# Causal attention rewritten in 64-row halves, with a lag of 22 steps between maxima and scores

## The chip, the cores and the metric

The kernel runs on one core of a Trainium2 chip. The metric is the device time of one execution in microseconds. The engines are TensorE (matmuls, PE in the rows), VectorE (DVE), ScalarE (ACT), GpSimd (POOL) and SyncE (SP), each with its own queue of instructions and synchronised by semaphores.

## The reference

Two layers over x of shape [2, 2048, 256], fp32. The first is an RWKV block with a feed-forward part, the second a causal attention and a feed-forward part with routed attention. The change touches only the attention of the second layer, and the last lines of the store of its queries and keys. What it computes, per batch row viewed as b = 2, t = 2048, with H = 16 heads of HD = 16:

```python
q = proj(wq, bq); k = proj(wk, bk); v = proj(wv, bv)
scale = 1.0 / np.sqrt(HD)
scores = jnp.einsum('bhqd,bhkd->bhqk', q, k) * scale
mask = jnp.triu(jnp.full((t, t), NEG, jnp.float32), k=1)
attn = jax.nn.softmax(scores + mask, axis=-1)
out = jnp.einsum('bhqk,bhkd->bhqd', attn, v)
```

The queries and keys are held as three bf16 pieces each (a value, its remainder, the remainder of that), and the score is a sum of products of pieces.

## The kernel before

`phase_qkv` writes the pieces of queries and keys to DRAM (`qk`). `phase_attention` works on eight groups of four heads (index i of 4 and a of 2). A group has four query chunks c of 512 columns, taken in the order 3, 2, 1, 0, and for each chunk 4(c+1) key blocks of 128: 40 steps in a group. Buffers Q and K hold two groups (index a).

Each group passes twice. First its **maxima**: for each 128 queries and 512 keys a matmul of queries against keys into one of three PSUM banks `MX`, and a VectorE reduction to the row maximum (`maxima`, L1227 and L1332). The contraction has 96 rows: six pairs of pieces of 16 rows (`PAIRS`). In the block on the diagonal a second matmul adds a mask (L1230). After a chunk, six small VectorE operations (`piece_step`) split the negated maximum into three bf16 pieces; TensorE turns them (`turn_max`, L1239), VectorE copies them to `mrow` (`row`, L1357), and SyncE puts them as three extra rows into Q, beside three rows of ones in K. Then the **scores**, transposed (`scores_t`, L1196, 99 rows), come with the maximum already subtracted; a mask matmul (L1199) is added on the diagonal; ScalarE takes the exponential of two heads at once (L1315), from two banks of two; and TensorE multiplies by the values with a column of ones (`pv`, L1210), four heads side by side in 32 array columns each, fp32, which is two records a head. After a chunk ScalarE copies the sums (`act_out`, L1300), TensorE turns them (`turn_out`, L1247) and VectorE divides (`out`, L1366, L1368).

The order is written out by hand. The scores of one group run beside the maxima of the next, step by step in the same c and n, so there is a first group with maxima alone and a last one with scores alone. In a step TensorE's queue holds score, maxima, score, maxima, for four heads, then the values of the step before. Maxima take their diagonal block first (n 0 to 3), scores last. The work of both turns stands in the third step of a chunk. The middle groups are in a `Fori` with two groups in its body.

SyncE loads a chunk of the group after next with 12 DMAs of 64 KB (`load`, L1169) when ScalarE has signalled `qk_free`. GpSimd copies the values to `Vg`.

Of the kernel before, what the change touches and what calls it, by code (L numbers as in the profile page):

```python
# [8 lines left out]
BF16 = mybir.dt.bfloat16  # L9
# [5 lines left out]
P = 128  # L15
# [955 lines left out]
PAIRS = (0, 0, 0, 1, 1, 2), (0, 1, 2, 0, 1, 0)  # L971
KQ = len(PAIRS[0]) * DA
ROWS = KQ + 3
# [3 lines left out]
def phase_qkv(kit, S, early):  # L977
# [4 lines left out]
    with Room(nc, "qkv") as r:  # L982
# [14 lines left out]
        with nc.Block() as block:  # L997
            @block.sync
            def _(sp):
# [11 lines left out]
                for s in range(B):  # L1011
                    sp.wait_ge(stored[s], 96)

            @block.scalar
            def _(act):
                early.wait(act)
                act.wait_ge(consts, 2)
                for s in range(B):
                    act.sem_inc(stored[s], 96)
# [9 lines left out]
                def step(now, following, before):  # L1029
# [7 lines left out]
                    if now:  # L1037
                        act.wait_ge(stored[now[1]], 96)
                        act.sem_inc(stored[now[1]], -96)
                        split(now[1], 0)  # L1040
                        split(now[1], 1)
# [87 lines left out]
def phase_attention(kit, S):  # L1129
# [7 lines left out]
    ident, identb, V, qk = S["ident"], S["identb"], S["V"], S["qk"]  # L1137
    with Room(nc, "att") as r:
        Q = r.sb("Q", [P, 2, NC, GH, CH], BF16)
        K = r.sb("K", [P, 2, NC, GH, CH], BF16)  # L1140
# [4 lines left out]
        mx = r.sb("mx", [P, 2, GH * CT, NC])  # L1145
        mneg = r.sb("mneg", [P, GH * CT])
        mrest = r.sb("mrest", [P, GH * CT])
        mp = r.sb("mp", [P, 3, GH * CT], BF16)
        mrow = r.sb("mrow", [3 * GH * CT, NC, P], BF16)
# [5 lines left out]
        masks, in_q = r.sem("masks"), [[r.sem(f"in{a}{c}") for c in range(NC)] for a in range(2)]  # L1155
# [3 lines left out]
        mp_ready, mt_done, mrow_ready = r.sem("mp_ready"), r.sem("mt_done"), r.sem("mrow_ready")  # L1159
        ov_done, o_ready, tr_done = r.sem("ov_done"), r.sem("o_ready"), r.sem("tr_done")  # L1160
        vg_ready, vg_free, steps, consts = r.sem("vg_ready"), r.sem("vg_free"), r.sem("steps"), r.sem("consts")
        chunks = list(range(NC))[::-1]

        def load(sp, i, a, c):

            for t, m in ((Q, 0), (K, 1)):
                for n, x in enumerate(PAIRS[m]):
                    src = qk[m, x, bass.ds(i, 1), 64 * a:64 * a + 64, c * CH:(c + 1) * CH]
                    sp.dma_start(t[DA * n:DA * n + DA, a, c],  # L1169
                                 src.rearrange("a (h d) t -> d (a h) t", d=DA)).then_inc(in_q[a][c], 16)  # L1170

        def sp_group(sp, mxg, nxt):

            for c in chunks:
                if mxg is not None:
                    sp.wait_ge(mrow_ready, 1)
                    sp.sem_inc(mrow_ready, -1)
                    for n in range(3):
                        sp.dma_start(Q[KQ + n:KQ + n + 1, mxg[1], c].rearrange("a h (r p) -> a (h r) p", p=P),
                                     mrow[n * GH * CT:(n + 1) * GH * CT, c]  # L1180
                                     ).then_inc(m_in[c], 16)
                if nxt is not None:
                    sp.wait_ge(qk_free, 1)
                    sp.sem_inc(qk_free, -1)
                    load(sp, nxt[0], nxt[1], c)

        LAST = 2 * sum(CT * (c + 1) for c in range(NC))

        def pe_group(pe, eg, mxg, before=None, first=False):
# [3 lines left out]
            def scores_t(c, n, e, hh):  # L1193
                r0 = (n - CT * c) * P if n >= CT * c else 0
                h = 2 * (e % 2) + hh
                mm = pe.matmul(ST[:, e % 2, hh, r0:], K[0:ROWS, eg[1], n // CT, h, n % CT * P:(n % CT + 1) * P],  # L1196
                               Q[0:ROWS, eg[1], c, h, r0:], start=True, stop=(n < CT * c))
                if n >= CT * c:
                    mm = pe.matmul(ST[:, e % 2, hh, r0:r0 + P], identb[:], below[:], start=False, stop=True)  # L1199
                if hh:  # L1200
                    mm.then_inc(st_done, 1)

            def pv(c, n, e, a):

                if n == 0 and (c < NC - 1 or before is not None):
                    pe.wait_ge(o_ready, 1)
                    pe.sem_inc(o_ready, -1)
                r0 = (n - CT * c) * P if n >= CT * c else 0
                for h in range(GH):
                    mm = pe.matmul(OV[32 * h:32 * h + 32, r0:], Vg[:, a, n, h], Pr[:, (e + h // 2) % 4, h % 2, r0:],  # L1210
                                   start=(n == 0), stop=(n == CT * c + CT - 1), tile_position=(0, 32 * h),
                                   skip_group_check=True)
                if n == CT * c + CT - 1:
                    mm.then_inc(ov_done, 1)

            def maxima(c, n, h):
                rr, w = n % CT, c - n // CT
                last = n // CT == 0
                cols = (rr + 1) * P if last else CH
                if h == 0 and rr == 0 and c == NC - 1:  # L1220
                    pe.wait_ge(in_q[mxg[1]][w], 16 * 2 * len(PAIRS[0]))
                    pe.sem_inc(in_q[mxg[1]][w], -(16 * 2 * len(PAIRS[0])))
                pe.wait_ge(mx_free, 1)
                pe.sem_inc(mx_free, -1)  # L1224
                bank = MX[:, u[0] % 3]
                u[0] += 1
# [1371 lines left out]
```

## Time and profile before

| | us |
|---|---|
| Median of 3 runs (3269.05 to 3275.74) | 3275.03 |
| Span of the profiled execution, first to last instruction | 3267.9 |
| TensorE busy, of the span | 2563.5 (78%) |
| VectorE busy | 1938.9 (59%) |
| ScalarE busy | 1305.9 (40%) |
| GpSimd busy | 48.7 (1%) |

The profiled execution is known by its span; the median of the runs lies 7.1 us above it. Busy shares are of the whole program; the attention phase has to be read from its own stages. Matmuls overlap in the pipeline, so the distance between two starts, and not the duration in a row, is what one costs in a stream. A row's duration of several instructions runs from the first start to the last end.

### The profile page before, as it was taken

To read this page: it belongs to the slowest core of one execution; us is meant where nothing else is said; L and a number is where in the kernel's file an instruction comes from. 1 tells how busy PE (TensorE), PEld (TensorE's weight loads), DVE (VectorE), ACT (ScalarE), POOL (GpSimd) and SP (SyncE) were. 2 spreads that over 40 slices of the span, in tenths; PEclk is the share of its full clock that TensorE was granted. 3 is DMA by queue.
4 is the path that set the end of the run, shared out by engine and by line. 5 is a ranking of instruction groups with operands and counts; after the bars stand their busy time and mean duration, and the time that the engine had idled before them with its cause. 6 is when DMAs were issued, how large, how long until landed. Compare 5 with 4: busy or idle time off the path is not lost. (4 is left out here: it accounts for less than half of the span.)

```text
span 3267.9 us, 42926 instructions
## 1 busy us (share of the span) xinstructions
PE 2563.5 (78%) x12543; PEld 1378.2 (42%) x12543; DVE 1938.9 (59%) x4351; ACT 1305.9 (40%) x2332; POOL 48.7 (1%) x69
## 2 busy tenths in 40 slices
PE   3188459995989758999999999995368787758796
PEld 1133236663557422334334333323235554445564
DVE  6859944444122448888878877824834469972323
ACT  2134323332331440566656656672135554412212
POOL 0000000000000002000000000000000000000000
PEclk7599779997999875899999999997689998969989
DMA  2100010000000132010111011001000000000000
GB/s 82 55 0 0 0 39 14 13 13 13 1 0 1 39 117 77 11 31 21 31 31 30 22 31 38 4 2 34 0 1 1 1 1 1 1 30 0 26 0 26
DMA packets 70599, 68.16 MB, mean 21 GB/s; under 512 B 12689, under 2 KB 68241, under 8 KB 70417
## 3 DMA queue, kind: packets, MB, share of 16 engines
q1 hardware_dynamic: 70416, 65.93, 6.8%
q8 instruction: 91, 1.49, 0.2%
q14 instruction: 92, 0.75, 0.1%
HBM read 48.72 MB, written 16.78 MB: 20 GB/s over the span
## 5 line engine op out<-in xcount | busy, mean ns | idle before, releaser
L1332 DVE TENSOR_REDUCE att_mx<-att_MX 128x1 f32<-128x512 f32 (+3 forms) x1280 | 706.8, 605 | 140.1 <-DVEq L1330 134.2
L1315 ACT ACTIVATE att_Pr<-att_ST 128x1024 f32<-128x1024 f32 (+3 forms) x640 | 550.8, 894 | 334.3 <-ACTq L1314 331.9
L1227 PE MATMUL att_MX<-att_K,att_Q 96*128 96x512 bf16 (+3 forms) x1280 | 469.5, 370 | 53.8 <-PEq L1224 49.9
L1196 PE MATMUL att_ST<-att_Q,att_K 99*128 99x512 bf16 (+3 forms) x1280 | 435.3, 353 | 16.1 <-PEq L1268 14.5
L1210 PE MATMUL att_OV<-att_Pr,att_Vg 128*32 128x512 f32 (+3 forms) x2560 | 301.1, 542 | 0.1
L1196 PEld LDWEIGHTS att_ST<-att_Q,att_K 99*128 99x128 bf16 x1280 | 122.4, 98 | 283.7 <-issue 232.7
L1227 PEld LDWEIGHTS att_MX<-att_K,att_Q 96*128 96x128 bf16 x1280 | 126.6, 99 | 226.2 <-issue 177.9
L712 PE MATMUL cmx_pF<-cmx_xm,cmw_Wfk 128*128 128x512 f32 x256 | 129.3, 653 | 22.5 <-PEq L710 22.5
L922 PE MATMUL ffn_pF<-ffn_fT,ffn_w1T 128*128 128x512 f32 x256 | 117.7, 616 | 17.3 <-PEq L920 17.3
L721 PE MATMUL cmx_pO<-cmw_Wfv,cmx_kf 128*128 128x256 f32 x512 | 114.6, 380 | 7.2 <-PEq L719 7.2
L1230 PE MATMUL att_MX<-att_above,identb 128*128 128x128 bf16 x512 | 119.5, 234 | 0.0
L938 PE MATMUL ffn_pO<-ffn_w2T,ffn_g 128*128 128x256 f32 x512 | 111.7, 379 | 0.0
L961 DVE TENSOR_TENSOR ffn_o<-ffn_pO,ffn_b 128x256 f32<-128x256 f32 x32 | 13.6, 425 | 165.0 <-DVEq L960 165.0
L1199 PE MATMUL att_ST<-att_below,identb 128*128 128x128 bf16 x512 | 110.8, 220 | 0.0
L634 ACT ACTIVATE cmx_kf<-cmx_pF 128x512 f32<-128x512 f32 x64 | 38.2, 597 | 178.8 <-ACTq L633 178.8
L1890 ACT ACTIVATE lgt_Pr<-lgt_pS,lgt_mx 128x128 f32<-128x128 f32 x256 | 89.9, 377 | 46.4 <-ACTq L1888 46.4
L721 PEld LDWEIGHTS cmx_pO<-cmw_Wfv,cmx_kf 128*128 128x128 f32 x512 | 96.2, 190 | 22.3 <-issue 9.8
L487 PE MATMUL wkv_ps<-hT,wkv_Wb 128*128 (+1 forms) x192 | 102.7, 618 | 0.0
L938 PEld LDWEIGHTS ffn_pO<-ffn_w2T,ffn_g 128*128 128x128 f32 x512 | 96.8, 190 | 13.3 <-issue 0.5
L1578 PE MATMUL rts_pA<-rts_Wo,rts_aT 128*128 128x256 f32 x128 | 46.5, 542 | 63.7 <-PEq L1574 63.7
L1850 PE MATMUL lgt_pu<-lgt_xT,lgw_Wq 128*128 128x512 f32 x128 | 71.5, 712 | 27.2 <-PEq L1842 27.2
L2446 DVE TENSOR_REDUCE hvy_mx<-hvy_pu 128x1 f32<-128x512 f32 x32 | 22.1, 689 | 115.8 <-DVEq L2445 115.8
(331 smaller groups left out, 4049.9 us busy)
## 6 DMA issues: line engine op xcount, KB each, us to landing
qk_pieces<-qkv_piece SPq DMA_DIRECT2D x48, 256.0 KB, 2.8
att_Q<-qk_pieces SPq DMA_DIRECT2D x192, 64.0 KB, 2.2
att_K<-qk_pieces SPq DMA_DIRECT2D x192, 64.0 KB, 2.2
nrm_xin<-in_x SPq DMA_DIRECT2D x8, 512.0 KB, 3.8
cmx_xin<-in_x SPq DMA_DIRECT2D x8, 512.0 KB, 3.8
out<-x SPq DMA_DIRECT2D x8, 512.0 KB, 2.9
nrm_wmod<-in_L_wmod SPq DMA_DIRECT2D x2, 1536.0 KB, 10.0
ffw_w<-in_w SPq DMA_DIRECT2D x2, 1024.0 KB, 6.9
```

Source lines behind the costliest of these rows:

```text
L487: mm = pe.matmul(ps[:, n, o], W[shift][n][:, k, o * P:(o + 1) * P], hT[:, k, s, bass.ds(i * CH + 1 - shift, CH)], start=(k == shift == 0), ...
L712: mm = pe.matmul(pF[:, o % 2], Wfk[:, k, o * P:(o + 1) * P], xm[:, s, 0, k], start=(k == 0), stop=(k == KD - 1))
L721: mm = pe.matmul(pO[:, j % 2, 0:D], kf[:, k, j * P:(j + 1) * P], Wfv[:, k], start=(k == 0), stop=(k == KH - 1))
L922: mm = pe.matmul(pF[:, m % 4], w1T[:, k, m * P:(m + 1) * P], fT[:, s, k], start=(k == 0), stop=(k == KD - 1))
L938: mm = pe.matmul(pO[:, j % 2, 0:D], g[:, s, k, j * P:(j + 1) * P], w2T[:, k], start=(k == 0), stop=(k == KH - 1))
L1196: mm = pe.matmul(ST[:, e % 2, hh, r0:], K[0:ROWS, eg[1], n // CT, h, n % CT * P:(n % CT + 1) * P], Q[0:ROWS, eg[1], c, h, r0:], start=True ...
L1199: mm = pe.matmul(ST[:, e % 2, hh, r0:r0 + P], identb[:], below[:], start=False, stop=True)
L1210: mm = pe.matmul(OV[32 * h:32 * h + 32, r0:], Vg[:, a, n, h], Pr[:, (e + h // 2) % 4, h % 2, r0:], start=(n == 0), stop=(n == CT * c + CT ...
L1227: mm = pe.matmul(bank[:, 0:cols], Q[0:KQ, mxg[1], c, h, rr * P:(rr + 1) * P], K[0:KQ, mxg[1], w, h, 0:cols], start=True, stop=not last)
L1230: mm = pe.matmul(bank[:, cols - P:cols], identb[:], above[:], start=False, stop=True)
L1315: act.activation(Pr[:, e % 4, :, r0:], ST[:, e % 2, :, r0:], ACT.Exp).then_inc(p_ready, 1)
L1332: return dve.tensor_reduce(mx[:, c % 2, h * CT + rr, w:w + 1], MX[:, (u[0] - 1) % 3, 0:cols], AX.X, ALU.max)
```

## The change

- **Array halves.** Q and K get a new layout: two heads (p, half) are kept in array rows 0 to 63 and 64 to 127, with 48 rows each of three products of pieces, in two parts. Scores need both parts (part 0 with the three rows of the maximum, 51 rows), maxima only the first. Matmuls of the two halves follow one another and write different banks. Masks become matmuls of 64 rows (`pick` against `above2` and `below2`, two parts), which are filled by 12 small DMAs from ScalarE before TensorE starts.
- **Order in a step.** Maxima of two heads, all scores, maxima of the other two heads, values of the step before.
- **Banks.** Scores use four banks, one a head; ScalarE takes four exponentials of 512 columns instead of two of 1024. Maxima keep three banks.
- **Lag.** Scores of a group's step 0 stand beside maxima of its step 22, so there are 22 steps of maxima alone, 298 with both, and 22 of scores alone (and two to finish).
- **Step lists.** `keys` and `tiles` reorder the blocks of a chunk, so that most diagonal blocks of maxima and of scores share a step.
- **Pieces of the maximum.** VectorE takes the negated maximum in one reduction, GpSimd does the four operations of the split.
- **Loads.** A chunk takes 24 DMAs of half the size. The first Q chunks are issued by SyncE and the first K chunks by ScalarE. Rows of ones in K come by DMA, not by a GpSimd memset. GpSimd fills `Vg` before it makes the masks. ScalarE signals `qk_free` after each chunk's output copy, which now stands before its fourth exponential of the next chunk's first step.

The diff, cut to its core:

```diff
+    keys[3] = [*range(8), 12, 13, *range(8, 12), 14, 15]
+    keys[2] = [8, 9, 10, 11, *range(8)]
+    keys[1] = [4, 5, 6, 7, *range(4)]
+    tiles[2] = [4, 5, 0, 1, 2, 3, *range(6, 12)]
+    LAG = 22
+    MAX_TURN = {(ENDS[c] + 2) % NS: c for c in range(NC)}
+    OUT_TURN = {(ENDS[c] + LAG + 2) % NS: c for c in range(NC)}
...
-        Q = r.sb("Q", [P, 2, NC, GH, CH], BF16)
+        Q = r.sb("Q", [P, 2, 2, NC, 2, CH], BF16)
-        Pr = r.sb("Pr", [P, 4, 2, CH])
+        Pr = r.sb("Pr", [P, 2, GH, CH])
-        ST = r.ps("ST", [P, 2, 2, CH])
+        ST = r.ps("ST", [P, 4, CH])
+        PIECES = ((0, 1, 0), (0, 1, 2)), ((1, 0, 0), (2, 1, 0))
...
+            renew(3)
+            if old is not None:
+                max_rows(sp, old[1], 0)
+            renew(2)
+            max_rows(sp, g[1], 3)
+            renew(1)
+            renew(0)
+            max_rows(sp, g[1], 2)
+            max_rows(sp, g[1], 1)
...
+            def maxima(c, n, p):
...
+                for half in range(2):
+                    k = slice(64 * half, 64 * half + MAIN)
+                    pe.wait_ge(mx_free, 1)
+                    pe.sem_inc(mx_free, -1)
+                    mm = pe.matmul(MX[:, (u[0] + half) % 3, 0:cols], Q[k, 0, mxg[1], c, p, rr * P:(rr + 1) * P],
+                                   K[k, 0, mxg[1], w, p, 0:cols], start=True, stop=(w < c))
...
+            def scores_t(eg, e, p):
...
+                for part in range(2):
+                    for half in range(2):
+                        if part == 0 and not (first and e == 0 and eg is mxg):
+                            pe.wait_ge(p_ready, 1)
+                            pe.sem_inc(p_ready, -1)
+                        k = slice(64 * half, 64 * half + MAIN + (3 if part == 0 else 0))
+                        mm = pe.matmul(ST[:, 2 * p + half, r0:], K[k, part, eg[1], n // CT, p, n % CT * P:(n % CT + 1) * P],
+                                       Q[k, part, eg[1], c, p, r0:], start=(part == 0), stop=(part == 1 and not diag))
...
+            for j in range(NS if mxg is not None else LAG + 2):
...
+                    maxima(*MSTEPS[j], 0)
...
+                    for p in range(2):
+                        scores_t(eg, e, p)
+                if mxg is not None:
+                    maxima(*MSTEPS[j], 1)
...
+                    pv(eg, e)
...
+                for p in range(2):
+                    for half in range(2):
                         act.wait_ge(st_done, 1)
                         act.sem_inc(st_done, -1)
...
+                        act.activation(Pr[:, e % 2, 2 * half + p, r0:], ST[:, 2 * p + half, r0:], ACT.Exp).then_inc(p_ready, 1)
+                        if e == HEADS_AT[c] and (p, half) == (1, 0) and not (first and e == 0):
+                            act_out(act, (c + 1) % NC)
...
+            def pieces():
+                pool.wait_ge(mneg_ready, 1)
...
+            pieces()
+            if fresh is not None:
+                pool.wait_ge(vg_free, 1)
+                pool.sem_inc(vg_free, -1)
+                pool_vg(pool, fresh[0], fresh[1])
+            for _ in range(NC - 1):
+                pieces()
...
+                pe.wait_ge(halves_in, 192)
```

## Rows read from the trace of the kernel before

**Rows 1.** Busy time of each engine in the stages before, in, and after attention:

```profile
core 0: us, PE busy (x) PEld busy (x) DVE busy (x) ACT busy (x) POOL busy (x), PEclk, DMA share, GB/s
1231.50:1321.60 90.10, 84.41 (x227) 20.03 (x227) 87.06 (x181) 0.00 (x0) 13.64 (x10) 0.52 0.24 61
1321.60:2141.50 819.90, 794.25 (x5508) 312.52 (x5508) 658.12 (x1452) 497.60 (x589) 8.57 (x24) 0.99 0.10 25
2141.50:2227.20 85.70, 77.66 (x571) 23.42 (x569) 5.65 (x32) 69.42 (x85) 0.00 (x0) 1.00 0.00 1
```

**Rows 2.** Value matmuls (L1210) in stretches of one group, 320 each:

```profile
1443.20:1558.20 115.00, 37.50 (x320) 6.29 (x320) 1.00 0.12 30
1558.20:1679.40 121.20, 37.73 (x320) 6.34 (x320) 0.97 0.12 31
...
2144.00:2227.20 83.20, 37.50 (x320) 6.32 (x320) 1.00 0.00 1
```

**Rows 3.** Timeline of one full step; start us, us, engine line, what:

```profile
1500.95 0.38 PE L1227 MATMUL att_MX<-att_K,att_Q 96*128 96x512 bf16 x1
...
1501.17 0.38 PE L1196 MATMUL att_ST<-att_Q,att_K 99*128 99x512 bf16 x1
...
1501.48 2.49 DVE L1332 TENSOR_REDUCE att_mx<-att_MX 128x1 f32<-128x512 f32 x4 [0.41 <-DVEq L1330]
...
1502.32 0.38 PE L1227 MATMUL att_MX<-att_K,att_Q 96*128 96x512 bf16 x1
...
1502.62 1.07 PE L1210 MATMUL att_OV<-att_Pr,att_Vg 128*32 128x512 f32 x8
...
1503.62 0.39 PE L1196 MATMUL att_ST<-att_Q,att_K 99*128 99x512 bf16 x1
```

**Rows 4.** Maxima alone, timeline of VectorE; then windows at the two stages' starts:

```profile
1275.87 8.45 DVE L1332 TENSOR_REDUCE att_mx<-att_MX 128x1 f32<-128x512 f32 x14
...
1321.60:1328.50 6.90, 5.74 (x24) 3.04 (x24) 3.16 (x14) 4.32 (x5) 0.00 (x0) 0.50 0.01 2
...
1231.50:1238.50 7.00, 6.57 (x33) 2.63 (x33) 6.05 (x15) 0.00 (x0) 7.00 (x1) 0.56 0.66 143
```

**Rows 5.** Timeline of TensorE in the light attention phase, 64-row halves:

```profile
2756.74 1.16 PE L1880 MATMUL lgt_pS<-hT 64*128 64x128 f32 x16
```

**Rows 6.** Timeline of a diagonal step with scores alone:

```profile
2213.88 1.08 ACT L1315 ACTIVATE att_Pr<-att_ST 128x512 f32<-128x512 f32 x2 [0.37 <-ACTq L1314]
...
2214.07 0.85 PE L1210 MATMUL att_OV<-att_Pr,att_Vg 128*32 128x384 f32 x8
...
2214.86 0.23 PE L1196 MATMUL att_ST<-att_Q,att_K 99*128 99x128 bf16 x1
...
2214.93 0.22 PE L1199 MATMUL att_ST<-att_below,identb 128*128 128x128 bf16 x1
```

**Rows 7.** Timeline of a step with both turns:

```profile
1665.82 0.66 PE L1247 MATMUL att_MX<-ident,att_O 128*128 128x128 f32 x4
...
1666.32 0.22 PE L1196 MATMUL att_ST<-att_Q,att_K 99*128 99x128 bf16 x1
...
1666.62 0.26 DVE L1366 RECIPROCAL att_rden<-att_MX 128x16 f32<-128x16 f32 x1 [0.37 <-DVEq L1363]
...
1667.66 2.48 DVE L1332 TENSOR_REDUCE att_mx<-att_MX 128x1 f32<-128x512 f32 x4
```

**Rows 8.** Timelines of SyncE's DMA issue and of GpSimd; DMA row of the page:

```profile
1223.84 2.69 SPq L1169 DMA_DIRECT2D att_Q<-qk_pieces  x6
...
1668.39 4.95 SPq L1169 DMA_DIRECT2D att_Q<-qk_pieces  x6
...
1238.95 3.51 POOL L1433 MEMSET att_Vg<- 128x4096 f32 x1
1242.94 2.79 POOL L1442 COPY att_Vg<-hT 128x256 f32 x8 [0.48 <-POOLq L1439]
...
att_Q<-qk_pieces SPq DMA_DIRECT2D x192, 64.0 KB, 2.2
```

More of the change, by code:

```diff
@@ L1184, in sp_group @@
                     sp.sem_inc(qk_free, -1)
[L1185 to L1205, printed above, removed]
+                    load(sp, fresh[0], fresh[1], c)
@@ L1401, in dve_group @@
-            if u[0] % 3 and mxg is not None:
-                dve.sem_inc(mx_free, -u[0] % 3)
-            if mxg is None:
-                out(0, eg)
-        N2 = 2 * B
+            u = [0 if first else AT]
+            for j in range(NS if mxg is not None else LAG + 2):
+                if mxg is not None:
+                    c, n = MSTEPS[j]
+                    for p in range(2):
+                        for half in range(2):
+                            last = maxima(c, n, p, half)
+                            if not (j == ENDS[c] and p == half == 1):
+                                last.then_inc(mx_free, 1)
+                    if j == ENDS[c]:
+                        ch.link(last)
+                        dve.sem_inc(mx_free, 1)
+                        dve.tensor_reduce(mneg[:].rearrange("p s x -> p (s x)"),
+                                          mx[:, c % 2, :, :, :, 0:c + 1].rearrange("p s h r w -> p (s h r) w"),
+                                          AX.X, ALU.max, negate=True).then_inc(mneg_ready, 1)
+                t_max, t_out = turns_at(j, mxg, old)
+                if t_max is not None:
+                    row(t_max)
+                if t_out is not None:
+                    out(t_out, mxg if t_out == NC - 1 else old)
@@ L1428, in _ @@
                                    pattern=[[1, P]], channel_multiplier=-1).then_inc(masks, 1)
[L1430 to L1443 removed]
+                for a in range(2):
+                    pool.drain()
+                    pool_vg(pool, 0, a)
@@ L1452, in _ @@
-                act_group(act, False, True, True)
-                act_group(act, False, True, False, last=True)
+                load(act, 0, 0, NC - 1, (1,))
+                act.wait_ge(masks, 2)
+                act.wait_ge(S["identb_ready"], 1)
+                for full, split in ((above, above2), (below, below2), (identb, pick)):
+                    for half in range(2):
+                        for part in range(2):
+                            act.dma_start(split[64 * half:64 * half + 64, part],
+                                          full[64 * part:64 * part + 64]).then_inc(halves_in, 16)
@@ L1455, in _ @@
+                for c in range(NC - 1)[::-1]:
+                    load(act, 0, 0, c, (1,))
+                act_group(act, first=True)
+                with act.Fori(0, N2 - 1) as _i:
+                    act_group(act)
+                    act_group(act)
+                act_group(act)
+                act_out(act, 0)
             @block.tensor
             def _(pe):
-                pe.wait_ge(masks, 2)
+                pe.wait_ge(halves_in, 192)
                 pe.wait_ge(S["identb_ready"], 1)
-                pe_group(pe, None, (0, 0), first=True)
```

391 lines of the change are left out of this document (190 added, 201 removed).

## The prediction

> **What bounds the kernel now.** I read the stage table first [rows 1]. The attention phase lies between the first maxima matmul at 1231.6 us and the last output at 2227.2: 995.6 of 3267.9 us. It has three stages: 90.1 us of maxima alone for the first group of heads, 819.9 us in which scores of one group run beside maxima of the next (seven groups), and 85.7 us of scores alone. In the middle stage TensorE is busy 794 of 820 us at a granted clock of 0.99, VectorE 658, ScalarE 498. So TensorE bounds it, and everything outside these three stages is left as it is by the change. Next the stage cut into groups, counted by the 320 value matmuls of each [rows 2]: 115.0 us a group, and 121.2 for one that holds a jump back of the `Fori` (the other such group has 119.9), so about 5.5 us more for each of two.
>
> Then one full step in order of time [rows 3]. A 512-column bf16 matmul starts every 0.22 us, eight of them (four scores, four maxima). The last maxima matmul is late: bank A was written from 1500.95, VectorE began on it at 1501.48 (0.53 later), one reduction takes 0.69, and the fourth maxima matmul, which reuses A (three banks), starts at 1502.32, 1.37 after A's own. The value matmuls start 0.30 after that and the next step's scores 1.00 later still. Together 2.90 us: 8 x 0.22 + 0.08 + 1.00 = 2.84, and 0.06 of bank wait. VectorE needs less: with maxima alone 14 reductions take 8.45 us [rows 4] and four take 2.49 [rows 3], so ten more are 5.96: 0.60 each, 2.39 us for four, and 2.49 less three times that, 0.69, for one alone.
>
> **What is removed and added on TensorE.** Maxima are taken from 48 rows instead of 96, and two heads share the array, one in rows 0 to 63, one in rows 64 to 127. So four heads cost two passes, if two halves run together. Scores keep six products, now in two parts of 48 (51) rows: eight matmuls, again in pairs, so four passes as before. No attention row shows two row halves together, but the light attention phase does: 16 matmul records of 64 rows and 128 fp32 columns take 1.16 us [rows 5]. One after the other, at two passes of 0.053 us each, they would need 1.71 us; and of the 1.16 us about 0.2 is the tail of the last (0.38 of duration for 0.22 of distance in [rows 3]), so 0.96/16 = 0.06 each, half of 0.107. I take full pairing, 0.22 us for a pair of 512 columns. The bounds are 0.22 and 0.44.
>
> Diagonal blocks add 64-row mask matmuls, 128 columns in two parts. A 128-column matmul follows the one before in 0.058 us [rows 6], and I take this for a pair too. The light phase's 128-column pairs need 0.112 us, but they are fp32 and hold two passes [rows 5]; that is the upper bound. With r the row block 0 to 3, a step's maxima then cost 0.35, 0.46, 0.56, 0.67 us and 0.44 where full; its scores, from r0 on, 1.11, 0.89, 0.67, 0.46, and 0.88 where full. The values are unchanged: 1.08 full with the 0.08 ahead of them [rows 3], and 0.87 with 384 columns (0.79 from its start to the next scores [rows 6]); for 256 and 128 I take 0.66 and 0.44.
>
> **What a full step becomes.** New order: maxima pair, scores, maxima pair, values. TensorE alone needs 0.44 + 0.88 + 1.08 = 2.40 us, VectorE 2.39. But there are still three banks: the step's fourth maxima matmul needs the bank of its first. Bank A is written at 0, comes free at 1.37 by the row above [rows 3], while TensorE gets there at 0.22 + 0.88 = 1.10. It waits 0.27, and since the values stand behind it in the queue, the step lasts 1.37 + 0.22 + 0.08 + 1.00 = 2.67 us. ScalarE has four exponentials of 512 instead of two of 1024. Two in a row take 1.08 us [rows 6], so at most 0.54 each, 2.16 a step, and it fits: the last one of a step starts at 0.22 + 0.22 + 0.51 + 3 x 0.54 = 2.57, ends by 3.2, and its bank is wanted at 2.67 + 0.66.
>
> **A group of 40 steps.** With a lag of 22 and the reordered lists the pairs are: 20 full with full; 4 full maxima with diagonal scores; 4 diagonal maxima with full scores; 12 diagonal with diagonal. The first: 20 x 2.67 = 53.4. The second, same bank wait, never under VectorE's 2.40: 2.67 + 2.45 + 2.40 + 2.40 = 9.9. The third: 2.31, 2.42, and 2.65, 2.89 where the mask matmul makes the bank later still: 10.3. The last: r against the same r, 2.54, 2.22, 2.23, 2.40; (2,0) twice 2.75, (3,1) twice 2.68, (0,2) and (1,3) twice 1.78 each: 27.4. Sum 101.0.
>
> Turns: `turn_out` takes 0.50 us of TensorE to the next scores and 0.05 of a switch ahead, and holds VectorE from 1666.62 to 1667.66, 1.04 us [rows 7], so the first reduction of the next step comes 0.6 late and its bank wait grows by that: 1.16 x 4. `turn_max` and its copy: 0.3 x 4. VectorE's own negated maximum and the link ahead of it: 0.2 x 4. Together 6.7. The six small VectorE operations for three bf16 pieces go to GpSimd as four; its smallest copies run 0.35 us [rows 8], with links at most 2.4 us, and 3.5 us lie between the last maximum of a chunk and its turn. If that cover were gone, half a us x 4.
>
> One stall is new: at each chunk's head `act_out` stands ahead of the fourth exponential, and waits for values that TensorE issues at the end of the step. Its copy (0.6) and the exponential come after, so the next step's last score pair is some 0.9 us late, of which 0.3 lies in a bank wait: 2.4 a group. Group: 101.0 + 6.7 + 2.4 = 110.1 us against 115.1.
>
> **Head, tail, queues.** The scores of a group start 22 steps after its maxima, not 40, so 298 steps instead of 280 have both, and the lone stages shrink. Head: 14 full steps at 2.39 and two diagonal blocks of four steps at 7.0, as the first block of before [rows 4]: 48 us for 90. Tail: 22 steps, 12 full at 2.24 (score bank, exponentials, bank again; the lone group now has 83.2 us for 40 steps [rows 2]), diagonals 16, three heads 2, turns 2, and 3 us of drain: 50 for 86. The start becomes later: SyncE issues a load in 0.45 us [rows 8]; ScalarE has 12 loads of K, then 12 copies of mask halves, then 2.2 us to land [rows 8], with the masks behind a memset of 3.5 us [rows 8] that hides under the loads. No row has a DMA from ScalarE; with SyncE's price TensorE starts at 1237.3, 5.7 later (0 if they cost nothing, 12 at twice the price).
>
> Per group SyncE issues 96 loads for 48, 43 us at 0.45 and 79 at the 0.82 seen near the jump [rows 8]; `max_rows` of chunk 3 is asked for at step 17, and the 24 loads ahead of it start at step 10 and end by step 14 to 18; it is needed at 22. So no cost. GpSimd's `pool_vg` waits for `vg_free` at step 22 with the pieces of chunk 2 (step 27) queued behind: 5 steps for 2.8 us [rows 8].
>
> **Sum.** Start 5.7, head 48, the first group's 18 steps with scores 48.8 (10 full 26.7, the eight others 19.1, turns and heads 3.0) and 3 for the clock, which stands at 0.50 in the first 6.9 us of the overlapped stage now [rows 4], seven groups 770, two jumps 11, tail 50: 936.5 against 995.6 us, 59 less. The profiled execution has a span of 3267.9 us, 7.1 under the median of 3275.0; I take 59 from the median: 3216 us.
>
> **Rivals.** (B) The bank wait is hidden and TensorE and VectorE set the pace at 2.40. The waits in my group are 5.4 in the full steps and about 2.6 in the others: 8.0 less, times 7.45 groups = 60, so 3156. For it: both engines' own sums; against it: the 1.37 us from a bank's matmul to its reuse, which the rows show at work already. The Trainium skill's page TensorEngine Tiling (Array Packing), section Performance Considerations, PSUM Bottleneck, says that tiling speeds up TensorE and not the emptying of PSUM, which may then bound. By that rule VectorE's 2.39 would be the step, which is this case.
>
> (C) Mask pairs cost 0.112 and not 0.058: 128 such passes a group, 6.9 us, times 8, less what falls into waits: +49, 3265.
>
> (D) Slower: halves don't pair fully in the array. A group has 52.3 us of pair passes (18.7 maxima, 33.6 scores). The gain of 59 us is 7.9 a group, so it decides from pairs that last 1.15 passes on. Fully one after the other a group would be 152 us, the whole 3216 + 42 x 7.45 + 20 = 3549. Against it: [rows 5], where the pair rate lies within 5% of perfect; but those halves have fp32 data, and no semaphore between them.
>
> (E) The clock. With maxima alone TensorE is busy 84 of 90 us and the granted clock is 0.52, about the 1.2 GHz level [rows 1]; in the overlapped stage it is 0.99. Now TensorE waits in each step. At half rate a full step is 2.6 + 1.7 + 0.15 = 4.4 us, 1.7 more, so 34 of 298 steps at that level undo the gain; all of them, about 3700. The skill's page TensorE: Matmul & The Clock Gate, section A second HAM failure mode, tells of kernels whose short waits between groups of matmuls over PSUM banks let the clock swing. By that rule this case would come. Against it: with scores alone TensorE waits 8 of 85.7 us, a tenth as in the new full step, and the granted clock there is 1.00 [rows 1].
>
> **Chances.** Forecast 0.50 (its own range 3195 to 3240), B 0.18, C 0.17, D 0.08, E 0.04, something else late 0.03. Range 3155 to 3268: from B to C, which leaves D and E out. 0.2% or 6.5 us is about what a measurement of this kernel can tell. Faster 0.84, same 0.05, slower 0.11.
>
> **What would show it.** Full steps of 2.67 us in the timeline, with maxima and score starts in pairs some 10 ns apart, and TensorE's `mx_free` wait ahead of the fourth maxima matmul; 2.40 there means B, more than 3.0 means D. Groups of 110 us. First scores at about 1285 us and the phase's end at 2168. Mask pairs at 0.06 (or 0.11, C). A granted clock of 0.98 or more in the middle. It would be wrong if the halves start one after the other, or if ScalarE's stall at chunk heads spreads over more than one step.

## The result, and the profile after

The changed kernel takes 3248.26 us (median of 4 runs, 3245.9 to 3252.02); the kernel before, beside it, 3272.53. The ratio is 0.993 (0.9916 to 0.9944): 24 us or 0.7% faster, and the forecast was 59. The profiled execution, 3.8 us above the median, has a span of 3250.1 us, only 17.8 under that of before, since it is 5.9 us longer behind the attention phase, where the change does nothing. Its attention phase, in the three stages of [rows 1]; the columns are those:

```profile
core 0: us, PE busy (x) PEld busy (x) DVE busy (x) ACT busy (x) POOL busy (x), PEclk, DMA share, GB/s
1236.40:1292.80 56.40, 46.27 (x155) 11.46 (x155) 47.99 (x90) 0.00 (x0) 0.83 (x4) 0.50 0.24 60
1292.80:2150.30 857.50, 814.50 (x7985) 344.07 (x7986) 688.10 (x1391) 556.93 (x1220) 33.39 (x144) 0.98 0.11 27
2150.30:2203.50 53.20, 47.71 (x474) 16.12 (x469) 5.41 (x25) 40.64 (x95) 0.83 (x4) 1.00 0.01 2
```

The phase takes 967.1 us against 995.6, and the forecast has 36 less than these 967.1. The stages say where:

| | forecast | measured | over |
|---|---|---|---|
| First maxima matmul at | 1237.3 | 1236.4 | -0.9 |
| Maxima alone | 48 | 56.4 | 8.4 |
| Overlapped: 48.8 + 3 + 770 + 11 | 832.8 | 857.5 | 24.7 |
| Scores alone | 50 | 53.2 | 3.2 |

The overlapped stage by groups of 320 value matmuls, as in [rows 2]:

```profile
core 0: us, PE busy (x) PEld busy (x), PEclk, DMA share, GB/s
...
1410.82:1523.92 113.10, 37.50 (x321) 6.29 (x321) 1.00 0.12 31
1523.92:1643.64 119.72, 38.14 (x320) 6.33 (x320) 0.98 0.12 30
1643.64:1758.30 114.66, 38.38 (x321) 6.34 (x321) 0.98 0.12 29
...
1993.46:2106.72 113.26, 37.50 (x320) 6.29 (x320) 1.00 0.04 9
```

The five groups without a jump have a mean of 113.5 us (the two not shown, 111.96 and 114.67), 3.4 over the forecast's 110.1; the two with a jump (the other 120.49) 6.6 more, against 5.5. From here on a step is timed from the start of one set of value matmuls to the start of the next, and numbered from 0 by its maxima. It opens with values that belong to the block two places before its scores. The full step is exactly the forecast's: 13 of the 20 take 2.67 or 2.68 us, the others hold an output turn, shorter values or the work at a chunk's end. One of the 13 (the answer to [rows 3]):

```profile
1702.89 1.07 PE L1301 MATMUL att_OV<-att_Pr,att_Vg 128*32 128x512 f32 x8
...
1703.89 0.39 PE L1257 MATMUL att_MX<-att_K,att_Q 48*128 48x512 bf16 x2
...
1704.12 1.04 PE L1281 MATMUL att_ST<-att_Q,att_K 51*128 51x512 bf16 x8
1704.99 0.64 PE L1257 MATMUL att_MX<-att_K,att_Q 48*128 48x512 bf16 x2
1705.23 0.09 PEld L1257 LDWEIGHTS att_MX<-att_K,att_Q 48*128 48x128 bf16 x1 [0.36 <-issue]
...
1705.57 0.64 PE L1301 MATMUL att_OV<-att_Pr,att_Vg 128*32 128x512 f32 x4
```

Two maxima matmuls of 512 columns go within 0.39 us, the scores begin 0.23 after them, so halves run as pairs, and eight score matmuls leave 0.87 to the third maxima matmul. The fourth gets its weights at 1705.23, 1.34 after the first, and starts 0.03 behind them. It is the bank's 1.37 us again. Values to values: 2.68 (forecast 2.67). So the three large suppositions, pairing, a bank's way and the clock (0.98), held, and most of the loss has to be in the steps that are not full.

One suspicion is a diagonal maxima pair. Both halves' mask matmuls (L1265) come behind the second half's wait for a bank. The second pair of a step (step 20, which also holds an output turn), in order of time:

```profile
1748.97 0.32 PE L1257 MATMUL att_MX<-att_K,att_Q 48*128 48x384 bf16 x1 [0.70 <-PEq L1256]
1749.45 0.32 PE L1257 MATMUL att_MX<-att_K,att_Q 48*128 48x384 bf16 x1 [0.16 <-PEq L1256]
1749.45 0.43 PE L1265 MATMUL att_MX<-att_above,att_pick 64*128 64x128 bf16 x4
```

The first half has its main product at 1748.97 and is done only after masks that start 0.48 later, when the other half's bank is free. The forecast had priced the masks as passes and not as something that holds the other half back. The other suspicion is a step whose maxima and scores are both diagonal, (0,2) by the forecast's names:

```profile
1791.99 1.06 PE L1301 MATMUL att_OV<-att_Pr,att_Vg 128*32 128x512 f32 x8
...
1793.17 0.39 PE L1281 MATMUL att_ST<-att_Q,att_K 51*128 51x256 bf16 x4
...
1793.39 0.28 PE L1289 MATMUL att_ST<-att_below,att_pick 64*128 64x128 bf16 x4
...
1793.51 0.39 PE L1281 MATMUL att_ST<-att_Q,att_K 51*128 51x256 bf16 x4
...
1794.13 0.09 PEld L1257 LDWEIGHTS att_MX<-att_K,att_Q 48*128 48x128 bf16 x1 [0.25 <-issue]
...
1794.42 1.07 PE L1301 MATMUL att_OV<-att_Pr,att_Vg 128*32 128x512 f32 x8
```

It takes 2.43 us, for a forecast of 1.78. The scores have 256 columns, but the values beside them (those at 1791.99) 512: they are those of a block two places earlier in the list. On the way stands the answer to case C: four mask matmuls from 1793.39 on, the next scores 0.12 later, so 0.06 us a pair. C fell.

### The profile page after: what moved, and what is told of

The parts are those of the page before. It is cut to its first block and busy times, and to the rows that moved or that the text cites. A ratio compares the mean times of both kernels' runs of the same rounds, so it can differ in the third digit from the quotient of the medians.

```text
span 3250.1 us, 50253 instructions
## 1 busy us (share of the span) xinstructions
PE 2524.0 (78%) x14847; PEld 1402.2 (43%) x14847; DVE 1933.8 (59%) x4192; ACT 1337.1 (41%) x2972; POOL 61.6 (2%) x196
## 5 line engine op out<-in xcount | busy, mean ns | idle before, releaser
L1375 ACT ACTIVATE att_Pr<-att_ST 128x512 f32<-128x512 f32 (+3 forms) x1280 | 582.5, 540 | 305.0 <-ACTq L1374 275.5
L1257 PE MATMUL att_MX<-att_K,att_Q 48*128 48x512 bf16 (+3 forms) x1280 | 352.2, 362 | 80.5 <-PEq L1256 71.2
L1281 PE MATMUL att_ST<-att_Q,att_K 51*128 51x512 bf16 (+7 forms) x2560 | 342.5, 349 | 15.4 <-PEq L1279 13.6
L1257 PEld LDWEIGHTS att_MX<-att_K,att_Q 48*128 48x128 bf16 x1280 | 101.6, 94 | 397.0 <-issue 378.1
L1281 PEld LDWEIGHTS att_ST<-att_Q,att_K 51*128 51x128 bf16 (+1 forms) x2560 | 143.5, 94 | 98.9 <-issue 49.8
L961 DVE TENSOR_TENSOR ffn_o<-ffn_pO,ffn_b 128x256 f32<-128x256 f32 x32 | 13.6, 425 | 165.0 <-DVEq L960 165.0
L1957 ACT ACTIVATE lgt_Pr<-lgt_pS,lgt_mx 128x128 f32<-128x128 f32 x256 | 89.9, 377 | 48.1 <-ACTq L1955 48.1
L1265 PE MATMUL att_MX<-att_above,att_pick 64*128 64x128 bf16 x1024 | 97.9, 224 | 0.0
L2317 PE MATMUL hvy_pu<-xn,hvy_G 128*128 x384 | 89.9, 400 | 0.0
```

What stands on the lines that cost most here:

```text
L1257: mm = pe.matmul(MX[:, (u[0] + half) % 3, 0:cols], Q[k, 0, mxg[1], c, p, rr * P:(rr + 1) * P], K[k, 0, mxg[1], w, p, 0:cols], start=True, ...
L1265: mm = pe.matmul(MX[:, (u[0] + half) % 3, rr * P:(rr + 1) * P], pick[k, part], above2[k, part], start=False, stop=(part == 1))
L1281: mm = pe.matmul(ST[:, 2 * p + half, r0:], K[k, part, eg[1], n // CT, p, n % CT * P:(n % CT + 1) * P], Q[k, part, eg[1], c, p, r0:], start ...
L1375: act.activation(Pr[:, e % 2, 2 * half + p, r0:], ST[:, 2 * p + half, r0:], ACT.Exp).then_inc(p_ready, 1)
L1957: last = act.activation(Pr[:, w % 2, h], pS[:, w % 2, h], ACT.Exp, bias=mx[:, w % 2, h:h + 1], accum_out=den[:, w % 2, h:h + 1])
```

## The experiments

Times are medians; the ratio is to the kernel before on the same chip. Edits that say "on e5" stand on e5_both.

**e1_masks_each.** Each half gets its masks right behind its own product:

```diff
                 for half in range(2):
                     ...
                     if w < c:
                         mm.then_inc(mx_done, 1)
-                if w == c:
-                    for part in range(2):
-                        for half in range(2):
-                            ...
+                    else:
+                        k = slice(64 * half, 64 * half + 64)
+                        for part in range(2):
+                            mm = pe.matmul(MX[:, (u[0] + half) % 3, rr * P:(rr + 1) * P], pick[k, part], above2[k, part],
+                                           start=False, stop=(part == 1))
+                        mm.then_inc(mx_done, 1)
```

> Edit: on a diagonal maxima pair each half gets its two mask matmuls right behind its own main matmul; in the changed kernel both halves' masks stand behind the second half's wait for a free bank. Theory 1 (the masks behind that wait make the diagonal maxima late, which is what the forecast missed): the head's two diagonal blocks go from 11.2 us to about 7 each, so 8 us there; a group loses 3 to 4.5 us on its 16 diagonal steps, times 7.45; together 30 to 38 us less than the changed kernel's 3248, so 3210 to 3220. Rival (the shortfall lies in turns and in ScalarE's stall at the chunk heads): the head gains at most 2 us and groups nothing, 3244 to 3250. A second rival: the masks lose their partner in the other row half, 0.11 us of TensorE for a block with r=0 and up to 0.28 for r=3, 32 pairs a group; where no bank wait covers it that is up to 6 us a group, and then the kernel is slower, up to 3270, although the head is faster.

3238.80 us, ratio 0.9904 (0.9889 to 0.9919). The stage of maxima alone went from 56.4 to 50.9 us. In a diagonal step of it, kernel after first, then this kernel:

```profile
1240.97 0.48 PE L1257 MATMUL att_MX<-att_K,att_Q 48*128 48x384 bf16 x1 [0.40 <-PEq L1256]
1240.97 0.58 PE L1265 MATMUL att_MX<-att_above,att_pick 64*128 64x128 bf16 x3
1241.30 0.47 PE L1257 MATMUL att_MX<-att_K,att_Q 48*128 48x384 bf16 x1
...
1242.41 0.47 PE L1257 MATMUL att_MX<-att_K,att_Q 48*128 48x384 bf16 x1 [0.64 <-PEq L1256]
```

```profile
1238.98 0.48 PE L1257 MATMUL att_MX<-att_K,att_Q 48*128 48x384 bf16 x1
1239.25 0.42 PE L1264 MATMUL att_MX<-att_above,att_pick 64*128 64x128 bf16 x2
1239.51 0.47 PE L1257 MATMUL att_MX<-att_K,att_Q 48*128 48x384 bf16 x1
...
1239.95 0.47 PE L1257 MATMUL att_MX<-att_K,att_Q 48*128 48x384 bf16 x1
```

Main products, 0.33 and 1.11 us apart before, now come every 0.44 to 0.53, with no wait before the ones shown. In the head theory 1 is shown, at 5.5 us of the 8 it named. In the groups it gave 1.0 us (mean of the five 112.6) where 3 to 4.5 were expected: as the account of the groups it fell.

**e1b_p1.** The same for a step's second pair alone (`elif p == 1`).

> Edit: as in e1_masks_each, but for a step's second maxima pair alone, whose second half is the one that waits for the bank of the same step's first reduction. Theory 1 with the loss of pairing taken in: the first pair of a step waits little beside scores, so this keeps nearly all the gain of the groups (3 to 4.5 us each) and loses half of the head's (4 of 8 us): 3212 to 3225, and at or below e1_masks_each if the lost pairing counts there. Rival (shortfall elsewhere): 3244 to 3250.

3236.72 us, 0.9902 (0.9887 to 0.9917), not to be told from e1. The head takes 52.3 us, its groups are those of e1. That the lost pairing of the masks costs anything is not seen.

**e2_act_late.** The copy of the output behind the fourth exponential:

```diff
-                        if e == HEADS_AT[c] and (p, half) == (1, 0) and not (first and e == 0):
+                        if e == HEADS_AT[c] and (p, half) == (1, 1) and not (first and e == 0):
```

> Edit: at a chunk's head ScalarE copies the finished output after the fourth exponential and not after the third. The forecast charged 2.4 us a group for the exponential that stands behind this copy's wait; the trace of the changed kernel shows about 2.1 (step 11 0.74 longer, step 19 1.0, two more 0.2 each). If that is the cause of these, a group gets 1.5 to 2.2 us shorter and the kernel 12 to 17 us, to 3231 to 3237. Rival (the next head's value matmuls wait for the copy anyway, which now ends half a us later): no gain, 3245 to 3252.

3233.66 us, 0.9891 (0.9876 to 0.9906), 15 us less than the changed kernel. Step 11 went from 3.19 to 2.67 us and step 19 from 3.20 to 2.44, the mean group to 111.6. With steps 23 and 39 the stall that the forecast charged at 2.4 us a group is worth 1.9.

**e4_plain_order.** `keys` and `tiles` without the four reordered lists.

> Edit: the lists of steps go back to the order of key blocks, so that fewer diagonal blocks of maxima and scores fall together (6 steps with both, 10 with diagonal maxima alone, 10 with diagonal scores alone, 14 full, instead of 12, 4, 4, 20). By the forecast's step prices a group is 101.0 us either way, so 3248 within 5 us. Theory 1 (a diagonal maxima pair's second half waits for its bank, and the masks with it): beside full scores the bank has been free for longer, so fewer of the steps stall, and the plain order gives up to 1 us a group back: 3240 to 3250. Rival (the order is worth something, since diagonal steps together leave TensorE's slack and VectorE's in the same place): 3260 or more.

3241.99 us, 0.9915 (0.9901 to 0.9928). The interval overlaps that of the change, but no reading of it makes the order a gain. Its phase, first maxima matmul to last value matmul, is 954.1 us against 963.2.

**e5_both.** e1 and e2 together.

> Edit: e1_masks_each and e2_act_late together. In their traces the attention phase, from the first maxima matmul to the last value matmul, is 951.2 and 947.7 us for 963.2 of the changed kernel, and they touch different steps (the head and the last steps of diagonal blocks, against the steps behind a chunk's head). If the two gains add, 963.2 - 12.0 - 15.5 = 935.7 us there, and 3220 us as a whole. Rival (what one takes away is a wait that the other's would have hidden): no better than the better of the two, 3233.

3223.96 us, 0.9864 (0.9846 to 0.9883). They add: 24.3 us less than the changed kernel, for 9.5 and 14.6. The phase, here to the last value matmul (963.2 us in the changed kernel), is 932.4 us (935.7 expected), but this execution lies 7.4 us under its median. The third line ends there too, and not with the last output, which came 4.0 us later in the changed kernel:

```profile
1233.94:1284.86 50.92, 48.39 (x155) 13.95 (x156) 48.13 (x90) 0.00 (x0) 0.83 (x4) 0.50 0.25 63
1284.86:2118.25 833.39, 805.86 (x7984) 348.86 (x7985) 684.23 (x1391) 554.02 (x1219) 33.38 (x144) 0.98 0.11 28
2118.25:2166.38 48.13, 46.77 (x463) 15.57 (x458) 4.62 (x20) 39.96 (x94) 0.83 (x4) 1.00 0.01 2
```

The overlapped stage has nearly the forecast's 832.8 us, by luck: this kernel has no ScalarE stall, for which the forecast held 2.4 us a group, so its groups, 110.4 in the mean of five, are still 2.7 over the 107.7 that the forecast would give it. The jumps are 5.7 more (116.81 and 115.50), near the 5.5.

**e6_one_half.** No row halves side by side: `k` is rows 0 to 63 for both.

> Edit: every attention matmul of the second row half reads rows 0 to 63 instead of 64 to 127 (so the second pair of heads is computed from the first's rows: that part of the output is left wrong), and no two row halves can run together. It prices the pairing. A group has 52.3 us of pair passes by the forecast, and in a full step TensorE would need 0.88 + 1.76 + 1.08 = 3.72 us for 2.40. If the pairs of the changed kernel run together as its trace shows (starts 4 ns apart), a full step goes from 2.67 to about 3.72 us, a group from 113 to about 150 and the kernel to 3500 to 3560. Rival (the start times are modelled, and the array takes the halves one after the other in part): full steps rise by less than 0.8 us and the kernel stays below 3450.

4051.32 us, ratio 1.2326 (1.2246 to 1.2406), far more than either expected. Where the clock is full, the step is as computed, 3.70 us from values to values; elsewhere it is not:

```profile
2102.86 1.06 PE L1301 MATMUL att_OV<-att_Pr,att_Vg 128*32 128x512 f32 x8
2103.86 0.60 PE L1257 MATMUL att_MX<-att_K,att_Q 48*128 48x512 bf16 x2
2104.30 1.89 PE L1281 MATMUL att_ST<-att_Q,att_K 51*128 51x512 bf16 x8
...
2106.56 1.06 PE L1301 MATMUL att_OV<-att_Pr,att_Vg 128*32 128x512 f32 x8
```

```profile
2095.47:2125.51 30.04, 30.04 (x178) 10.54 (x176) 20.62 (x32) 16.85 (x34) 0.00 (x0) 1.00 0.02 4
2187.00:2222.00 35.00, 35.00 (x106) 9.73 (x99) 12.58 (x26) 9.85 (x19) 0.83 (x4) 0.50 0.06 15
```

The first fence is the timeline of a full step, the second two windows, the later one at the lower level of the clock, 1.2 GHz, with TensorE busy all the time. There a full step takes 7.09 us. So pairing is full in the changed kernel (a pair costs 0.22, two alone 0.44), and case D fell.

**e7_two_banks.** `% 3` becomes `% 2` for MX, with two banks given free at the start.

> Edit: two banks for the maxima instead of three. It tests whether the 2.67 us of a full step is a bank's way from its matmul to its reuse. Bank wait theory: the step's third maxima matmul now takes the first's bank (free 1.37 us after it was written) and the fourth takes the second's (another reduction of 0.60 later, at 1.97), so a full step is 1.97 + 0.22 + 0.08 + 1.00 = 3.27 us and perhaps 0.1 more for the next step's second half; 0.6 to 0.7 on some 300 steps, less where the blocks are diagonal: 3380 to 3440 us as a whole. Rival (2.67 us is the pace of something else, such as VectorE or ScalarE with their semaphores): full steps of at most 2.8 us and at most 3290.

3473.39 us, 1.0631 (1.0607 to 1.0654). A full step at full clock is 3.27 us, as computed from the banks; the third and fourth maxima matmuls, here and in the windows behind:

```profile
1823.83 0.43 PE L1257 MATMUL att_MX<-att_K,att_Q 48*128 48x512 bf16 x2
1824.05 1.16 PE L1281 MATMUL att_ST<-att_Q,att_K 51*128 51x512 bf16 x8
1825.20 0.37 PE L1257 MATMUL att_MX<-att_K,att_Q 48*128 48x512 bf16 x1
1825.80 0.37 PE L1257 MATMUL att_MX<-att_K,att_Q 48*128 48x512 bf16 x1 [0.23 <-PEq L1256]
1826.10 0.64 PE L1301 MATMUL att_OV<-att_Pr,att_Vg 128*32 128x512 f32 x4
```

```profile
1815.20:1819.50 4.30, 4.30 (x21) 0.98 (x20) 2.62 (x5) 1.22 (x3) 0.00 (x0) 0.60 0.02 4
1823.00:1835.00 12.00, 11.32 (x78) 3.68 (x71) 9.29 (x16) 7.43 (x15) 0.00 (x0) 1.00 0.00 1
```

They start 1.37 and 1.97 us after the first, the two numbers of the expectation. The whole is 33 us over its upper end, and the first window shows what it left out: full steps of 4.36 us at a granted clock of 0.60. That the bank's way sets the step is shown; case B fell.

**e8_full_values.** `r0 = 0` in `pv`.

> Edit: the value matmuls of the diagonal blocks take all 512 columns instead of those from the diagonal on (with stale exponentials ahead of it, so the output is wrong there). TensorE gets 0.21, 0.42 and 0.64 us more in the steps whose values are a diagonal block's, 5.1 us a group. It tests where the missing 3 us of a group went. Theory 2: the forecast put the short values into the step of their own scores, but they are issued a step later, where a bank's reduction ends last; so the short values buy hardly anything, the wait takes their place, and full ones cost at most 1.5 us a group and 12 us as a whole: 3248 to 3260. Rival (short values are worth what they take off TensorE, and the loss is elsewhere): 5 us a group, 3285 to 3290.

3270.20 us, 1.0003 (0.9993 to 1.0012): 22 us more, 2.9 a group. That is neither: short values are worth 2.9 of the 5.1 us that they take off TensorE, and 2.2 go into waits.

The run also settles what sets a step like (0,2) or (1,3). Step 1 has maxima and scores of (1,3), as step 37 has, but 384 columns of values where step 37 has 512; they take 2.21 and 2.42 us. With full values step 1 takes 2.42 as well:

```profile
1705.02 1.07 PE L1301 MATMUL att_OV<-att_Pr,att_Vg 128*32 128x512 f32 x8
...
1707.44 0.64 PE L1301 MATMUL att_OV<-att_Pr,att_Vg 128*32 128x512 f32 x4
```

In e4_plain_order the order of blocks gives step 37 the 384 columns, and it takes 2.21 us. So these steps follow the values that run beside their scores, and not the scores' own.

**e9_lag20, e10_lag20_plain, e11_lag19, e12_plain_both.** On e5: `LAG = 20`; the same with the plain order; `LAG = 19`; the plain order at 22.

> Edit on top of e5_both: the scores follow the maxima 20 steps later instead of 22. Two steps that were alone at either end (2.55 us of maxima, 2.2 of scores) fall together (2.8 us for both): 2 us a step less, 4 us in all. The lists of steps stay as they are, so 20 no longer brings the diagonal blocks of maxima and scores together, but their scores beside full maxima. If the alignment is worth nothing, 3220 against the 3224 of e5_both; if diagonal steps together are worth 1 us a group or more, 3224 to 3235. The maximum row of the first chunk is turned at the end of step 17 and has 2 steps instead of 4 to come through two DMAs; a rival: TensorE waits for it, 1 us a group or more.

> Edit on top of e9_lag20: the plain order of key blocks as well. The plain order alone was 6 us faster than the change's (3242 against 3248) and 9 us less in its trace's phase. If that is independent of the lag, this is 3 to 9 us under e9_lag20. Rival (it was the masks' wait, which e1's edit has removed already): equal to it within 3 us.

> Edit on top of e5_both: a lag of 19. Another 2 us less at the ends. But the first chunk's maximum row has only one step between its turn (end of step 17) and its use (start of step 19): copy, semaphores, two DMA issues of 0.45 us and about 2.2 us to land are some 4 us against 2.7. So TensorE waits about 1.5 us a group, 12 us in all: 3225 to 3235. If the row comes in 2.7 us, 3218.

> Edit on top of e5_both: the plain order of key blocks, at the lag of 22. It asks whether the reordering, the change's last part, is worth anything once the masks no longer wait behind the second half's bank. If its loss (6 us in e4_plain_order against the changed kernel) came from that wait, this equals e5_both within 3 us; if not, it is 4 to 8 us faster; if the order was of use all along, slower.

3225.33 (ratio 0.9866), 3221.86 (0.9854), 3238.30 (0.9901) and 3219.04 us (0.9852, 0.9836 to 0.9869). A smaller lag does shorten the ends, by 4.7 and 4.0 us at 20, but the groups with a jump take 119.6 and 120.3 us for 116.8 and 115.5 and the others about half a us more, which gives it all back. At 19 it loses 14 us. Which part of the jump takes the time wasn't looked into; that less lag leaves less room for the late loads and maximum rows there is an argument only. The plain order is 5 and 3 us faster in the medians, with overlapping intervals in both pairs: it is no worse than the reordering. **e12 is 1.5% under the kernel before**; e5, e9 and e10, and e14 and e15 below, lie within 0.15% of it, with overlapping intervals.

**e13_turn_no_mults.** On e5, `out` without its four multiplications. **e14_turn_later**, on e5, and **e15_plain_later**, on e12: output turns of chunks 2, 1 and 0 at `ENDS[c] + LAG + 3`.

> Edit on top of e5_both: at a turn of the output VectorE does the reciprocal and leaves the four multiplications out (0.62 us of VectorE in 1.5; the attention's output is not written). It prices VectorE's share of a turn. The forecast put 1.16 us on a turn, 0.55 of it TensorE's transposes and 0.6 VectorE's delay of the next reductions. In e5_both a full step with a turn takes 3.98 us for 2.67, so 1.31. If VectorE's time goes into the wait one to one, the step becomes 3.36 and a group, with four turns, 2.5 us shorter: 3224 - 19 = 3205. Rival (TensorE's transposes and its own path set the turn's price, VectorE's work hides): less than 0.2 us a turn, 3218 to 3224.

> Edit on top of e5_both: the output turns of three of the four chunks a step later (steps 12, 20, 24 instead of 11, 19, 23). In e5_both the step of diagonal on diagonal behind the turn of step 19 takes 4.25 us, that behind step 11's and 23's 3.98. Theory 3 (a turn costs more where the steps around it are short, since VectorE has no slack there): moved on by one, the turns of steps 12 and 20 fall on steps with still shorter scores and values (2.46 and 2.69 us without a turn), where VectorE is behind already; price up by 0.1 to 0.5 us each: 3224 to 3232. Rival (a turn costs 1.3 us wherever it stands, and 4.25 is the block's own): no change, 3224 within 3.

> Edit on top of e12_plain_both: the same move of three output turns by a step. If turns have one price, 3219 within 3 us; by theory 3, 3219 to 3226; faster by more than 3 us only if the step behind a finished chunk is a bad place for another reason (the copy of the output by ScalarE has ended just before).

e13: 3204.20 us (0.9795, 0.978 to 0.981), 20 less, the number that its theory had. A full step with a turn, e5 first, then e13:

```profile
1740.10 0.39 PE L1257 MATMUL att_MX<-att_K,att_Q 48*128 48x512 bf16 x2
...
1740.81 0.62 DVE L1403 TENSOR_TENSOR hT<-att_MX,att_rden 128x64 f32 x4 [0.24 <-DVEq L107]
...
1741.35 1.89 DVE L1386 TENSOR_REDUCE att_mx<-att_MX 128x1 f32<-128x512 f32 x3
...
1742.18 0.37 PE L1257 MATMUL att_MX<-att_K,att_Q 48*128 48x512 bf16 x1 [0.24 <-PEq L1256]
```

```profile
1732.28 0.39 PE L1257 MATMUL att_MX<-att_K,att_Q 48*128 48x512 bf16 x2
...
1733.11 1.89 DVE L1386 TENSOR_REDUCE att_mx<-att_MX 128x1 f32<-128x512 f32 x3 [0.35 <-DVEq L1384]
...
1733.94 0.37 PE L1257 MATMUL att_MX<-att_K,att_Q 48*128 48x512 bf16 x1 [0.19 <-PEq L1256]
```

The fourth maxima matmul comes 1.66 us after the first instead of 2.08, since VectorE reaches the step's reductions 0.83 instead of 1.25 after it: 0.42 of the 0.62 us, so not one to one. Steps 12, 24 and 0 each lose 0.42 or 0.43, and step 20, whose maxima and scores are diagonal, 0.42 in one group and 0.77 in the next. The two traces lie only 13.6 us apart, so part of the agreement with 3205 is luck between medians.

The 0.77 has its own reason. Step 20 takes 3.90 us in every other group of e5 and 4.25 in those between, and VectorE's four multiplications show the difference, here in one group and the next:

```profile
1615.62 0.62 DVE L1403 TENSOR_TENSOR hT<-att_MX,att_rden 128x64 f32 x4 [0.24 <-DVEq L107]
...
1728.91 0.36 DVE L1403 TENSOR_TENSOR hT<-att_MX,att_rden 128x64 f32 x2 [0.24 <-DVEq L107]
1729.52 0.35 DVE L1403 TENSOR_TENSOR hT<-att_MX,att_rden 128x64 f32 x2 [0.25 <-issue]
```

In the second VectorE pauses for 0.25 us between two multiplications, with no wait for another engine. What the pause is, no run shows.

e14 and e15: 3225.70 (0.9858) and 3224.29 us (0.9851). e14 is e5 within its runs. Its trace has the same three steps without a turn: 2.67, 2.66 and 2.67 us, where e5 has 3.98, 3.90 or 4.25, and 3.98. So a turn costs 1.31 us beside full blocks and 1.24 beside diagonal ones, and 1.59 there with the pause. Moved on, it costs 1.30, 1.18 (1.53 with the pause, which now falls into the other groups) and 1.30. Theory 3, that short steps make a turn dearer, fell: without the pause they make it a little cheaper, and moving turns is no gain. e15 has e12's ratio (0.9852), so the 5 us between their medians, taken on two chips, say nothing for it either.

## Why the forecast was wrong

It had the right sign and the right pace of a full step, and its range held the time; of the gain of 59 us only 24 came. By its own steps:

- **Full step, pairing, mask pairs.** Right: 2.68 us for 2.67, and e6 and e7 move it by as much as pairs and banks say. Mask pairs take 0.06 us. Three banks for four maxima matmuls are what keeps TensorE from 2.40. The Trainium skill's page TensorEngine Tiling (Array Packing), section Gotcha 1: PSUM Pressure, says that row tiles write to different PSUM banks and that tiling so raises the demand for banks. The trace agrees: two row halves take two banks at a time, and 0.27 us of each full step is a wait for one.
- **The head, "two diagonal blocks of four steps at 7.0, as the first block of before".** Failed. The first block of before has one head per bank, each released by its own mask. Here the masks of two halves stood behind one wait: 5.5 us of the 8.4 that were missing, shown by e1. In e1's trace the first block takes 7.3 us and the second 8.0, and steps 16 and 17, with the negated maximum and its turn behind them, 2.9 and 3.0 for 2.39: the forecast had no turn in the head. That is 2.4 of the other 2.9, read from one trace and not tried.
- **The groups' last class, 27.4 us for twelve steps.** Failed, and it is the largest error. The four steps (0,2) and (1,3) were priced at 1.78, a number whose working the prediction does not show. By its own terms, with the short values of their own scores, TensorE needs 1.68 and 1.36 for them, 6.1 us for the four. But the values beside them are of the block two places earlier, mostly 512 columns; with these the same terms give 8.0. Steps 36 and 37 take 2.43 and 2.42 us, step 1 2.21 and step 0, less its turn of 1.31, 2.22 (e5): 2.2 us more than the forecast's 7.1, and 1.9 of that are the values. e8 and e4 show it for (1,3): its time goes with the columns of these values, 2.42 for 512 and 2.21 for 384. Three of the (r,r) steps, without a turn, take 2.44, 2.66 and 2.69 us (e5, e14) for 2.22, 2.23 and 2.40: 0.9 more. Of these the first is what the terms give with full values, 0.46 + 0.89 + 1.08 = 2.43. Part of the short values falls into full steps instead, where VectorE's four reductions (2.39 us) end them, as in steps 14 and 15.
- **Masks behind the second wait, not in the sum.** 1.0 us a group (e1).
- **Output turns at 1.16.** Too low by 0.15 for three, and for the one beside diagonal blocks by 0.08 or, with VectorE's pause, 0.43: 0.7 a group (e13, e14).
- **ScalarE's stall, 2.4 a group.** Right in kind and place, 1.9 in size (e2). It was the one self-made loss that the forecast saw; a change of one index takes it away.
- **Jumps 5.5.** 6.6 in the changed kernel, 5.7 once the two stalls are gone.
- **Tail, 50.** 53.2, 3.2 over. To the last value matmul it is 49.2 us, and 48.1 in e5, so ScalarE's stall at two chunk heads is 1.1 of it; the rest was not followed.
- **Clock.** The mean is 0.98 as hoped; 3 us had been set aside for the stage's start. The two groups at 0.98 without a jump take 1.5 us more than the two at 1.00 (114.66 and 114.67 against 113.10 and 113.26); that is 3 us which the forecast had at nothing, and what lowers the clock there was not tried. Case E did not come: 0.27 us of wait in every 2.67 left a group at 1.00. The Trainium skill's page TensorE: Matmul & The Clock Gate, section A second HAM failure mode, lets short waits over PSUM banks swing the clock; in the full steps here it does not agree, in the groups next to a jump (0.98) and in e7 (0.88 to 0.97 in four windows of 100 us) it may.

The stages add up: 8.4 + 24.7 + 3.2 - 0.9 = 35.4 us from 1231.6 us to the phase's end. Of the 24.7, 3.4 x 7 are the groups and 2.2 the jumps, while the rest of the stage, with what was rounded, is some 1.5 under. In the mean group, 1.0 (masks), 0.7 (turns), 3.1 (diagonal on diagonal) and 0.6 (clock) stand against 0.5 less for the stall and 1.2 for three steps priced too high: steps 14 and 15 take 2.39 us each for 2.67, step 3 2.26 (e5) for 2.89. That makes 3.7 for 3.4.

## What to carry to other kernels

Where two matmuls share an array and each needs its own bank, give every result all it needs before the wait for the next bank. Price a software-pipelined step (one whose scores, exponentials and values belong to different blocks) with the operands that it really issues, stage by stage with its own offset, and not with those of one index. A step that saves work on TensorE is worth only what the engine behind it can follow; adding the short parts of two lists in one step buys less than it seems, and here the reordering made for it bought nothing.

## What the runs showed of the hardware

- With unpaired matmuls of mostly 48 rows (e6) the granted clock fell to 0.50 for long stretches, though TensorE was busy 35.00 of 35.00 us; the mean over the program was 0.766 against 0.883. The changed kernel does the same work in pairs at 0.98. So pairs of row halves were worth about 800 us here: of these 250 to 310 were expected from pass times, and the rest goes with the lower clock. Why the clock falls there was not tried.
- In e7 a full step of 4.36 us at 0.60 stands next to others of 3.27 at 1.00. The changed kernel too has short stretches at the lower level, 1.2 GHz: 0.50 from 1641.40 to 1648.20 us, with TensorE busy 6.35 of 6.80.
- VectorE's way of a bank is the same 1.37 us whether the matmul has 96 rows or 48, and a second bank behind it comes free 0.60 later.
